# Queries split pair by pair, two pairs in the second stage, and scores on either side of the turned scores

**Trace summary.** One profiled execution on the slowest core, in us unless ns is written; L12 is line 12 of the kernel. 1 busy time (PEld: TensorE's weight loads), 2 busy tenths in 40 slices (PEclk: granted clock), 3 DMA queues, 4 the chain that ended last, 5 costly groups with the idle time before them and its releaser, 6 DMA issues. The chain is left out here.

```text
span 439.3 us, 6401 instructions
## 1 busy us (share of the span) xinstructions
PE 313.1 (71%) x2220; PEld 203.1 (46%) x2220; DVE 265.5 (60%) x578; ACT 135.3 (31%) x278; POOL 128.0 (29%) x173
## 2 busy tenths in 40 slices
PE   1655759838469650560899888798489998978884
PEld 0434435415358430210565545356377776756343
DVE  3886544488897739570578866759236642457054
ACT  1323224455402210010566555220045442424010
POOL 1954223430300024010111210077760004720472
PEclk9958755979959985555699999699689998999699
DMA  7300799479997002896234300593899984995333
GB/s 250 110 0 2 129 126 137 57 265 343 343 342 239 0 0 37 179 143 74 95 106 127 119 7 2 222 414 117 297 402 339 357 297 122 332 359 178 106 108 96
DMA packets 59733, 76.62 MB, mean 174 GB/s; under 512 B 5243, under 2 KB 55163, under 8 KB 57875
## 3 DMA queue, kind: packets, MB, share of 16 engines
q1 hardware_dynamic: 44227, 54.32, 42.2%
q10 hardware_dynamic: 12080, 12.42, 11.8%
q0 software_dynamic: 3392, 9.44, 6.3%
HBM read 41.37 MB, written 34.70 MB: 173 GB/s over the span
## 5 line engine op out<-in xcount | busy, mean ns | idle before, releaser
L1360 DVE TENSOR_REDUCE c_nm<-pm 128x2 f32<-128x512 f32 x64 | 41.0, 684 | 28.5 <-PE pm L1428 27.8
L1325 ACT ACTIVATE c_pT<-c_pe 128x1024 f32<-128x1024 f32 x32 | 32.8, 1024 | 38.8 <-PE c_pe L1447 38.8
L1678 POOL DMA_INDIRECT expert_rows_in<-XN,d_slots x32 | 31.9, 998 | 15.8 <-issue 15.8
L1447 PE MATMUL c_pe<-c_QS,KS 99*128 99x256 bf16 x128 | 20.8, 288 | 15.8 <-DMA c_QS<-max_parts 15.8
L1428 PE MATMUL pm<-KS,c_QS 96*128 96x256 bf16 x128 | 26.9, 321 | 6.4 <-DMA c_QS<-q_parts 3.6
L1966 PE MATMUL pm<-ident,d_xg 128*128 128x128 f32 x144 | 22.4, 305 | 9.2 <-DMA d_xg<-expert_rows_in 9.2
L1115 PE MATMUL po<-WGU,ident 128*128 128x256 f32 x72 | 19.5, 431 | 9.3 <-DVE WGU L1044 8.0
L1286 POOL TENSOR_TENSOR c_nmr<-c_nmT,c_nms 16x128 f32<-16x128 f32 x8 | 3.3, 418 | 73.0 <-ACT c_nmT L1315 73.0
L1855 DVE TENSOR_TENSOR d_sgs<-d_pgu,d_sgs 128x256 f32<-128x256 f32 x18 | 7.6, 424 | 27.7 <-ACT d_sgs L1733 27.6
L1974 PE MATMUL d_pgu<-d_WGU,d_xgT 128*64 128x128 f32 x384 | 23.9, 277 | 0.2 <-issue 0.2
L1966 PEld LDWEIGHTS pm<-ident,d_xg 128*128 128x128 f32 x144 | 17.5, 154 | 13.0 <-DMA d_xg<-expert_rows_in 10.3
(11 more groups left out here) (288 smaller groups left out, 696.5 us busy)
## 6 DMA issues: line engine op xcount, KB each, us to landing
expert_rows_in<-b_zeros SPq DMA_DIRECT2D x6, 2048.0 KB, 16.4
d_xg<-expert_rows_in SPq DMA_DIRECT2D x18, 512.0 KB, 7.6
expert_rows_out<-d_hs ACTq DMA_DIRECT2D x16, 512.0 KB, 7.3
d_WGU<-w_gu_dram SPq DMA_DIRECT2D x3, 2048.0 KB, 10.9
expert_rows_out<-b_zeros SPq DMA_DIRECT2D x2, 2048.0 KB, 18.0
KS<-k_parts SPq DMA_DIRECT2D x6, 512.0 KB
d_WD<-w_down_turned_dram SPq DMA_DIRECT2D x3, 1024.0 KB, 13.4
c_QS<-q_parts ACTq DMA_DIRECT2D x6, 384.0 KB, 13.2
```

Source lines behind the costliest of these rows:

```text
L1325: nc.scalar.activation(pT[:, b % 2, u // 2, 4 * (u % 2):4 * (u % 2) + 4, :], PE2[u % 2][:, :].rearrange("p (h q) -> p h q", h=4), ACT.Exp, ...
L1360: nc.vector.tensor_reduce(nm[:, b % 2, h, :], PM[h % 2][:, :].rearrange("p (c l) -> p c l", c=NC), X_AXIS, ALU.max, negate=True).then_inc( ...
L1447: last = nc.tensor.matmul(PE2[u % 2][:, k * T:(k + 1) * T], KS[0:ROWS + 3, b, h0 + k, c * P:(c + 1) * P], QS[0:ROWS + 3, b, h0 + k, :], st ...
L1678: pool.indirect_dma_start(out=XG[hh][:, :], out_offset=bass.IndirectOffsetOnAxis(ap=slots[:, hh, i:i + 1], axis=0), in_=XN[:, HB * hh + i ...
```

**Timings so far.**

| | before |
|---|---|
| median of three runs | 442.26 us |
| the profiled execution's own time | 441.03 us |
| its span | 439.3 us |
| mean granted TensorE clock | 0.835 |
| PE busy | 313.1 us (71%) |
| VectorE busy | 265.5 us (60%) |
| ScalarE busy | 135.3 us (31%) |
| GpSimd busy | 128.0 us (29%) |

**Computes.**

```python
x = x + L0_xattn(layernorm(x), ctx_2048, ...)            # stage a
x = x + L0_ffn(layernorm(x), conv_w, Wq, Wk, Wv, Wg, router_w, Wout)   # stage b
x = x + L1_xattn(layernorm(x), ctx_2048, ctx_2048, gamma)  # stage c
x = x + L1_ffn(layernorm(x), ...)                        # stage d, 64 experts, top 4

def L1_xattn(q, k, v, gamma):
    h = 8                                   # dq = dv = 128 // 8 = 16
    qh, kh, vh = (a.reshape(B, h, 16, 256) for a in (q, k, v))
    qk = jnp.einsum('bhdq,bhdl->bhql', qh, kh) / 4.0
    sm = jax.nn.softmax(qk, axis=-1)
    ret = jnp.einsum('bhql,bhdl->bhdq', sm, vh)
    return gamma * ret.reshape(B, 128, 256)
```

**Change tried.** For the third stage the split of queries is made in four groups of two blocks. ScalarE writes the first bf16 part and the f32 value straight from the residual; TensorE subtracts the parts so far from the value in PSUM, by the identity and a bf16 matrix of -1 on its diagonal; ScalarE copies the rest to the next bf16 part. Groups 0 and 1 are split in stage b, and group 0 is also stored and loaded there; group 1 is stored and loaded at the start of stage c; groups 2 and 3 are split in stage c around the first rounds. The residual of stage b moves from TensorE and ScalarE to VectorE, the moments for stage c are taken pair by pair in stage b (the last four blocks together), and the values are transposed in stage b. All q transfers of stage c go on the queue of SyncE, on which the maxima's go too. In a round, one head's scores come ahead of the turned scores and one behind. Buffers are laid over others to make room, `xnorm(0)` of the first stage moves ahead of the moments of blocks 2 to 7, and the ones rows are loaded in smaller pieces; these parts are left out below.

```diff
+class Queries:
+
+    GROUPS = ((0, 2), (2, 4), (4, 6), (6, 8))
+
...
+    def moments(q, nc, link, stats, lo, hi):
+        for b in range(lo, hi):
+            last = nc.vector.bn_aggr(q.mv[:, b, :], stats[:, b, :])
+        link(last)
+        return nc.vector.tensor_scalar(q.vare[:, lo:hi], q.mv[:, lo:hi, 1], EPS, None, ALU.add)
+
+    def shifts(q, nc, lo, hi):
+        return nc.vector.scalar_tensor_tensor(q.shift[:, lo:hi], q.mv[:, lo:hi, 0], -1.0, q.rstd[:, lo:hi], ALU.mult, ALU.mult)
+
+    def normed(q, nc, X, xn, g):
+        lo, hi = q.GROUPS[g]
+        for b in range(lo, hi):
+            nc.scalar.activation(q.parts[g][:, 0, b - lo, :], X[:, b, :], ACT.Identity, bias=q.shift[:, b:b + 1], scale=q.rstd[:, b:b + 1])
+        for b in range(lo, hi):
+            last = nc.scalar.activation(xn[:, b, :], X[:, b, :], ACT.Identity, bias=q.shift[:, b:b + 1], scale=q.rstd[:, b:b + 1])
+        return last
+
+    def next_part(q, nc, bank, g, j):
+        lo, hi = q.GROUPS[g]
+        return nc.scalar.copy(q.parts[g][:, j, :, :], bank.rearrange("p (b t) -> p b t", t=T))
+
+    def rest(q, nc, bank, xn, ident, g, n):
+        lo, hi = q.GROUPS[g]
+        for b in range(lo, hi, 2):
+            half = bank[:, (b - lo) * T:(b - lo + 2) * T]
+            nc.tensor.matmul(half, ident[:, :], xn[:, b:b + 2, :].rearrange("p b t -> p (b t)"), start=True, stop=False)
+            for j in range(n):
+                last = nc.tensor.matmul(half, q.minus[:, :], q.parts[g][:, j, b - lo:b - lo + 2, :].rearrange("p b t -> p (b t)"), start=False, stop=(j == n - 1))
+        return last
+
+    def store(q, eng, g):
+        eng.wait_ge(q.s_act, (3, 6, 10, 12)[g])
+        eng.dma_start(q.qd[g], q.parts[g]).then_inc(q.s_qd, 16)
+
+    def load(q, eng, g, rows):
+        if rows[0] == 0:
+            eng.wait_ge(q.s_qd, 16 * (g + 1))
+            if g:
+                eng.wait_ge(q.s_qin, 16 * 6 * g)
+        for j in rows:
+            eng.dma_start(q.QS[g][16 * j:16 * (j + 1), :, :, :].rearrange("d h b t -> d h (b t)"),
+                          q.qd[g][:, QPART[j], :, :].rearrange("(h d) b t -> d h (b t)", h=8)).then_inc(q.s_qin, 16)
+
+    def rows(q, n, b, h):
+        return q.QS[b // 2][0:n, h, b % 2, :]
...
+            queries.store(sp, 0)
+            queries.load(sp, 0, range(6))
...
+            pool.memset(VO[:, :, :, :, 16:32], 1.0)
...
+            for g, (lo, hi) in enumerate(((0, 2), (2, 4), (4, 8))):
+                pool.wait_ge(shared.s_mv, 7 + g)
+                pool.tensor_tensor(queries.rstd[:, lo:hi], queries.vare[:, lo:hi], half[:, 0:hi - lo], ALU.pow).then_inc(shared.s_rstd, 1)
...
-            def take_sums(i):
-                l = (0, 1, 2, 3, 6, 7, 4, 5)[i]
-                act.wait_ge(s_y2, i + 1)
-                nc.scalar.copy(X[:, l, :], PJ[i % 2][:, 0:T]).then_inc(s_x2, 1)
+            def first_query_part(g):
+                act.wait_ge(queries.s_shift, g + 1)
+                queries.normed(nc, X, on, g).then_inc(queries.s_act, 1)
+
+            def next_query_part(g, j):
+                act.wait_ge(queries.s_pe, 2 * g + j)
+                queries.next_part(nc, rests[g], g, j).then_inc(queries.s_act, 1)
...
+            for i in range(NG):
+                act.wait_ge(s_vt, i + 1)
+                nc.scalar.copy(VO[:, 2 * i:2 * i + 2, :, :, 0:16].rearrange("p b c h n -> p (b c h) n"), PX[i % 2][:, :].rearrange("p (x n) -> p x n", n=16)).then_inc(s_vz, 1)
             weight_of_choice(1)
             for g, (lo, hi) in enumerate(NORMED):
                 act.wait_ge(s_O, (4, 6, 8)[g])
                 nc.scalar.activation(sq[:, lo:hi, :], sums(lo, hi - lo).rearrange("p (l t) -> p l t", t=T), ACT.Square).then_inc(s_sq, 1)
                 act.wait_ge(s_ve, g + 1)
                 nc.scalar.activation(std[:, lo:hi, :], ve[:, lo:hi, :], ACT.Sqrt).then_inc(s_std, 1)
+                if g == 1:
+                    next_query_part(0, 1)
                 for j, l in enumerate(range(lo, hi)):
                     i = (0, 4, 6)[g] + j
                     act.wait_ge(s_ot, i + 1)
                     if i >= 2:
                         act.wait_ge(s_y2, i - 1)
                     nc.scalar.copy(oT[:, i % 2, 0:T], PX[i % 2][:, 0:T]).then_inc(s_ots, 1)
-                    if i % 2:
-                        take_sums(i - 1)
-                        take_sums(i)
+                if g == 1:
+                    next_query_part(0, 2)
+                if g == 2:
+                    next_query_part(1, 1)
+                    next_query_part(1, 2)
+                if g < 2:
+                    first_query_part(g)
...
-            def moments(i):
+            def residual(i):
                 l = (0, 1, 2, 3, 6, 7, 4, 5)[i]
+                dve.wait_ge(s_y2, i + 1)
+                nc.vector.tensor_tensor(X[:, l, :], PJ[i % 2][:, 0:T], X[:, l, :], ALU.add).then_inc(s_x2, 1)
                 dve.wait_ge(s_x2, i + 1)
-                nc.vector.bn_stats(stats[:, l, :], X[:, l, :])
+                ins = nc.vector.bn_stats(stats[:, l, :], X[:, l, :])
+                if i % 2:
+                    link(ins)
+
+            def attend(i):
+                choice_weights(i)
+                products(i)
+
+            def query_moments(lo, hi):
+                return queries.moments(nc, link, stats, lo, hi)
+
+            def query_shifts(g):
+                dve.wait_ge(shared.s_rstd, 7 + g)
+                queries.shifts(nc, *queries.GROUPS[g]).then_inc(queries.s_shift, 1)
...
+            conv(3)
             for i in range(4):
                 attend(i)
-                if i == 1:
-                    conv(3)
             absolute(1)
             rotate_q(1)
             choices(1)
@@ -1085,20 +1189,27 @@
             head_norm(0)
             scale(0)
             attend(5)
-            moments(0)
-            moments(1)
-            attend(6)
-            moments(2)
-            moments(3)
+            residual(0)
+            residual(1)
+            query_moments(0, 2).then_inc(shared.s_mv, 1)
+            choice_weights(6)
+            query_shifts(0)
+            products(6)
+            residual(2)
+            residual(3)
+            query_moments(2, 4).then_inc(shared.s_mv, 1)
             head_norm(1)
             scale(1)
-            attend(7)
-            moments(4)
-            moments(5)
+            choice_weights(7)
+            query_shifts(1)
+            products(7)
+            residual(4)
+            residual(5)
             head_norm(2)
             scale(2)
-            moments(6)
-            moments(7)
+            residual(6)
+            residual(7)
+            query_moments(4, 8).then_inc(shared.s_mv, 1)
...
+            turn(3)
             project(4)
-            turn(3)
             project(5)
             project(6)
             project(7)
+            pe.wait_ge(s_y, NG)
+            for i in range(NG):
+                if i >= 2:
+                    pe.wait_ge(s_vz, i - 1)
+                for j in range(2):
+                    for c in range(2):
+                        last = nc.tensor.transpose(PX[i % 2][:, (2 * j + c) * P:(2 * j + c + 1) * P], C[:, 2 * i + j, c * P:(c + 1) * P], ident[:, :])
+                last.then_inc(s_vt, 1)
...
-                l = (0, 1, 2, 3, 6, 7, 4, 5)[i]
                 if i >= 2:
                     pe.wait_ge(s_x2, i - 1)
                 for c in range(2):
-                    nc.tensor.matmul(PJ[i % 2][:, 0:T], oT[:, i % 2, c * P:(c + 1) * P], wo[:, c, :], start=(c == 0), stop=False)
-                nc.tensor.matmul(PJ[i % 2][:, 0:T], ident[:, :], X[:, l, :], start=False, stop=True).then_inc(s_y2, 1)
+                    last = nc.tensor.matmul(PJ[i % 2][:, 0:T], oT[:, i % 2, c * P:(c + 1) * P], wo[:, c, :], start=(c == 0), stop=(c == 1))
+                last.then_inc(s_y2, 1)
+
+            def first_rest(g):
+                pe.wait_ge(queries.s_act, 3 * g + 1)
+                queries.rest(nc, rests[g], on, ident, g, 1).then_inc(queries.s_pe, 1)
+
+            def second_rest(g):
+                pe.wait_ge(queries.s_act, 3 * g + 2)
+                queries.rest(nc, rests[g], on, ident, g, 2).then_inc(queries.s_pe, 1)
 
             for i in range(5):
                 sum_values(i)
@@ -1166,15 +1294,19 @@
             project_out(2)
             project_out(3)
             sum_values(6)
+            first_rest(0)
             transpose_gated(4)
             transpose_gated(5)
+            second_rest(0)
             project_out(4)
             project_out(5)
             sum_values(7)
+            first_rest(1)
             transpose_gated(6)
             transpose_gated(7)
             project_out(6)
             project_out(7)
+            second_rest(1)
...
-        def parts_of_q(eng, g):
-
-            lo, hi = GROUPS[g]
-            eng.wait_ge(s_q, g + 1)
-            for h in range(H):
```

(158 more changed lines are left out.)

51 lines of the change are left out of this document (23 added, 28 removed).

**Estimate beforehand.** The prediction took the joint of stages b and c to be bound by transfers: turned scores about 30 us earlier, less 6 us given back, gain 24 us; 442.3 - 24 = 418 us, range 409 to 428 us.

**After the run.**

| | before | after |
|---|---|---|
| median of four runs | 441.58 us (440.83 to 443.26) | 409.29 us (407.59 to 415.41) |
| the profiled execution's own time | 441.03 us | 408.43 us |
| its span | 439.3 us | 406.8 us |
| mean granted TensorE clock | 0.835 | 0.88 |
| PE, VectorE, ScalarE, GpSimd busy | 313.1, 265.5, 135.3, 128.0 us | 308.9, 251.2, 146.4, 127.7 us |

The account below looks back on a forecast made before the run.

Parts of the forecast that it names:

- bound by transfers, not by an engine: Joint of stages b and c: 48.5 us from 160.1 to 208.6 us hold only two blocks of scores.
- I add about 3 us to stage b for residuals, moments and rests: End of stage b: added work lengthens it about 3 us, so stage c's scores start near 166 us.
- from the first scores to the turned ones: Start of stage c: maxima 5.5 us, their split and two transfers some 7 us; turned scores start near 178 us.
- The total of what is given back: Stage c's rounds: rests about 2 us, transfers 2 us on each of rounds 1 to 3, score order returns 2; net 6.
- The way to the other side: First four rounds' maxima wait 6 to 7 us each, stage b adds 4 us: about 443 us; chance of slower 0.02.

**Why the prediction was right on the direction and too small by 9 us.**

The prediction gave a gain of 24 us, to 418 us in a range of 409 to 428; the gain was 33 us, to 408.4.

**Main cause: the queries' split and transfers no longer stand between stage b and the scores.** Before, 23.5 us lay between stage b's last moments and stage c's first scores, with TensorE busy for 4.0 us of them. The first store of query parts was issued 8.5 us into that gap, when the moments, the normalisation and the split of two blocks were done on VectorE and GpSimd; store and loads took the other 15.0 us. So "bound by transfers, not by an engine", as the prediction has it, is true of two thirds of the gap.

```profile
168.53 5.13 SPq L1245 DMA_DIRECT2D q_parts<-WSH  x8
```

In the changed kernel blocks 0 and 1 are split, and those queries stored and loaded, while stage b still works, and 2.2 us remain. With the split of blocks 0 to 3 and the transfers of blocks 0 and 1 put back into stage c, all else as changed, the kernel took 431.8 us instead of 408.4: 23.4 of the 33 us gained. The Trainium skill, page "DMA: Bandwidth & Descriptors", section "Rules for kernel authors", advises issuing a DMA early, computing, and waiting on its semaphore late. The trace agrees: 10.3 us of that experiment's delay were pair 0's store and loads.

**Second cause: the first maxima no longer wait behind bulk queries.** The prediction named this wait (13.4 us before block 0's turned scores), and it is gone. With twelve more loads put ahead of the maxima on their own queue a wait of 7.3 us came back and the kernel took 422.4 us, 13.9 us more. That bulk on the other queue made the wait before is read from the times of the transfers (last section), not from an experiment. The effects of the runs, 23.4, 13.9 and, for the orders below, 6.0 us, add up to more than the gain: those twelve loads are extra bytes, and the maxima's wait overlaps with other work.

**The step that failed: "I add about 3 us to stage b for residuals, moments and rests".** Stage b ended 6.9 us earlier instead, an error of 10 us on the path, more than the whole miss. The term failed twice.
- Two changes of order, both told with the change, were not priced: the first pair is normalised ahead of the other blocks' moments, and the last pair is turned and convolved ahead of the projections. Stage b started 2.4 us earlier, the second half's choices came another 4.1 us earlier, and a wait of VectorE of 3.0 us went. With these orders put back alone stage b ended 5.8 us later, the first scores started 5.8 us later, and the kernel took 414.4 us.
- The added work was booked as if it lay on the path. With the orders put back and all of the added work left in, stage b took 69.3 us from the start of its first shift to the start of its last moments; before the change it took 70.5. Splitting two pairs cost it nothing: with that taken out it took 66.0 us, with it 66.1. The residual cost VectorE eight operations of 0.42 us, but waits became shorter by as much: before, VectorE waited 7.5 us for ScalarE to copy the sums, after the change 3.5 us for TensorE's sums themselves. That the one pays for the other is read from the waits, not from an experiment. VectorE's waits in stage b, before and after (us in total, times, longest):

```profile
DVE stats L1067 <- ACT X L943: 7.5, 6, 4.4
```

```profile
DVE X L1157 <- PE ps L1274: 3.5, 2, 3.1
```

**A smaller error the other way: from the first scores to the turned ones.** The prediction put 12 us there, eight maxima and then the split and transfer of the maxima. It took 16.4 us. The maxima's load was issued at 165.6 us, and TensorE shows no wait for it at 171.8; what ends last is TensorE's program order. The second block's scores come first, with three rests of the split between them; the rests take 6.9 of the 13.1 us that TensorE is busy there, at a mean granted clock of 0.69, and VectorE idles 3.0 and 2.3 us for scores behind them.

**The total of what is given back was right, in part by luck.** The prediction booked 6 us: 2 for rests, 2 on each of three rounds for query and weight transfers on the queue of the maxima, less 2 for the order of scores. The rounds became 5.9 us longer. But only the last of the four rests runs in the rounds, and no run prices the terms one by one. The waits of TensorE for the maxima of the later blocks add up to 6.4 us in five places, where they were 2.4 us in three places before. The wait is not all that is lost: after the waits of 2.35 and 2.13 us the granted clock is 0.51 and 0.50 (1.2 GHz) for some 5.5 us, and four matmuls that take 0.60 us elsewhere take 1.03 and 1.04; behind the first of these stretches it is 1.00 (2.4 GHz) again. After a wait of 0.71 us the same four took 0.61 us. The stretches (length, busy time of PE, weight loads, VectorE, ScalarE and GpSimd, granted clock, DMA share, GB/s):

```profile
180.45:186.00 5.55, 5.55 (x35) 2.70 (x39) 1.54 (x3) 1.90 (x4) 1.12 (x3) 0.51 0.76 168
186.00:191.00 5.00, 4.00 (x40) 2.48 (x32) 4.23 (x9) 3.08 (x4) 0.00 (x0) 1.00 0.38 145
200.60:206.00 5.40, 5.39 (x35) 2.61 (x39) 1.38 (x2) 1.74 (x4) 1.12 (x3) 0.50 0.56 196
```

The order of scores in a round stays unsettled: with it undone the kernel took 413.1 us, 4.6 us more, with overlapping intervals.

**The way to the other side did not come.** It asked for 6 to 7 us of wait in each of the first four rounds; the longest was 2.35 us. A likely reason, which no run tests, is that the queries come as pairs: one pair's loads (median 3.9 us to landing) are short beside a round of 9 to 11 us.

**What to carry to other kernels.**

Where two stages meet, look for the chain between the last result of one and the first matmul of the next, and ask how much of it a part of the data can do early: here splitting half of the queries early, and having a quarter of them loaded in time, was worth 23.4 us. Cut a bulk transfer to what the next round needs: a store of 12 KB on which everything waited took 14.2 us beside the bulk, 10.3 us behind it, and 1.4 us at its shortest. Price every moved line in a diff, also those that look like tidying (three of them were worth 6.0 us here), and look for waits that added work can fill before charging it to the path.

**What was not expected of the hardware.**

Before, block 0's maxima went on SyncE's queue while the bulk queries ran on ScalarE's. The other queue did not help: the views of the tile `max_parts` give these times from issue to landing of the eight stores, before, after, and with the bulk ahead.

```profile
DMA to landing us min/median/max: 1.4/1.5/14.2
```

```profile
DMA to landing us min/median/max: 1.4/2.3/4.5
```

```profile
DMA to landing us min/median/max: 1.4/3.8/10.3
```

In the kernel before, the same small transfer landed in 1.5 us at the median, and in 14.2 us for block 0. That store was issued at 191.9 us, behind six loads of 384 KB on the other queue, and had landed at 206.1 us. Those loads' bytes move until 205 us, and none after that:

```profile
186.27 2.89 ACTq L1248 DMA_DIRECT2D c_QS<-q_parts  x6
...
191.89 0.30 SPq L1263 DMA_DIRECT2D max_parts<-c_nms  x1
...
206.07 0.27 SPq L1265 DMA_DIRECT2D c_QS<-max_parts  x1
```

```profile
204.00:205.00 1.00, 0.00 (x0) 0.00 (x0) 0.00 (x0) 0.00 (x0) 0.00 (x0) 0.50 1.04 123
205.00:205.50 0.50, 0.00 (x0) 0.00 (x0) 0.00 (x0) 0.00 (x0) 0.00 (x0) 0.50 0.00 0
205.50:206.00 0.50, 0.00 (x0) 0.00 (x0) 0.00 (x0) 0.00 (x0) 0.00 (x0) 0.50 0.00 0
```

So the store landed only when the bulk was through. The Trainium skill, page "DMA: Bandwidth & Descriptors", section "Queues, rings and completion order", says that each DMA engine takes turns between queues packet by packet; taken alone, that would let a small transfer on its own queue pass the bulk. It says too that the write of the semaphore lands only after every earlier write of that engine, over all queues. The 14.2 us don't fit the first alone, and they fit the second; no run here tells the second from other reasons.
